# A fused adaLN, attention and MoE block in which v is made inside the last q tile, with fillers between the modulation matmuls

**Profile.** The page is one execution under the profiler, slowest core; times in us unless marked ns, Lnnn a source line. Parts: engine busy times, 40 slices in busy tenths (PEclk is TensorE's granted clock), DMA queues, the critical chain, the costliest instruction groups (busy, mean ns, idle before and its releaser), DMA issues.

```text
span 328.0 us, 4766 instructions
## 1 busy us (share of the span) xinstructions
PE 307.0 (94%) x1749; PEld 162.4 (50%) x1749; DVE 220.7 (67%) x360; ACT 167.5 (51%) x325; POOL 100.2 (31%) x123
## 2 busy tenths in 40 slices
PE   7999999969999999999999999999969799999991
PEld 3544234324334334343343343345446699999990
DVE  7677748857999999999899999534577313222321
ACT  1132328756887887878878878756211032111110
POOL 6326749544999200000000000001007732222231
PEclk9799999998999999999999999999797799999998
DMA  7734333796543754346433542203004168010100
GB/s 231 262 97 147 113 80 99 243 313 154 180 141 79 268 178 137 93 130 179 142 81 136 179 131 54 78 2 130 0 18 160 61 171 272 25 31 32 34 27 27
DMA packets 25072, 40.30 MB, mean 123 GB/s; under 512 B 3349, under 2 KB 16949, under 8 KB 24922
## 3 DMA queue, kind: packets, MB, share of 16 engines
q1 hardware_dynamic: 22490, 32.00, 31.4%
q0 software_dynamic: 2560, 8.01, 8.0%
HBM read 29.88 MB, written 10.26 MB: 122 GB/s over the span
## 4 chain that ended last, share of the span: by engine, by line
PE 84%; DVE 7%; DMA 3%; issue 2%; ACT 2%; POOL 1%; SPq 0%; POOLq 0%; DVEq 0%; ACTq 0%
PE bank L1159 20%; PE bank L1187 18%; PE max_pair L1148 10%; PE max_pair L1411 9%; PE bank L1426 8%; PE bank L1044 3%; DVE sb_negmax L798 2%; PE bank L1062 2%; DMA sb_qx<-sb_shift_rows 2%; PE max_pair L1015 2%; PE bank L1372 2%; DMA sb_experts<-wmod_in 1%; PE bank L1053 1%; PE max_pair L1208 1%; PE bank L1068 1%
## 5 line engine op out<-in xcount | busy, mean ns | idle before, releaser
L798 DVE TENSOR_REDUCE sb_negmax<-max_pair 128x2 f32<-128x1024 f32 x128 | 151.3, 1220 | 23.6 <-PE max_pair L1148 23.6
L679 ACT ACTIVATE sb_probs<-bank 128x512 f32<-128x512 f32 x256 | 133.8, 602 | 36.6 <-PE bank L1159 36.3
L1159 PE MATMUL bank<-sb_qx,sb_kx 64*128 64x512 f32 x256 | 89.3, 470 | 4.1 <-DMA sb_qx<-sb_shift_rows 3.0
L1159 PEld LDWEIGHTS bank<-sb_qx,sb_kx 64*128 64x128 f32 x256 | 36.0, 185 | 74.3 <-ACT sb_probs L679 62.1
L1187 PE MATMUL bank<-sb_probs,sb_vx 128*18 128x512 f32 x512 | 68.6, 608 | 0.5
L1148 PE MATMUL max_pair<-sb_kx,sb_qx 62*128 62x512 f32 x256 | 57.8, 435 | 0.5 <-DVE sb_negmax L798 0.4
L539 POOL TENSOR_TENSOR sb_rstd<-sb_rstd,sb_minus_half 128x4 f32<-128x4 f32 x2 | 2.1, 1028 | 135.5 <-DVE sb_rstd L750 135.5
L1148 PEld LDWEIGHTS max_pair<-sb_kx,sb_qx 62*128 62x128 f32 x256 | 25.4, 187 | 14.9 <-issue 4.7
L707 ACT ACTIVATE sb_late<-max_pair 128x512 f32<-128x512 f32 x16 | 9.6, 597 | 41.1 <-PE max_pair L1411 41.1
L1411 PE MATMUL max_pair<-sb_attn,sb_experts 128*128 128x128 f32 x256 | 29.8, 275 | 0.6 <-DVE sb_attn L969 0.6
L1411 PEld LDWEIGHTS max_pair<-sb_attn,sb_experts 128*128 128x128 f32 x256 | 29.5, 192 | 1.0 <-issue 0.7
(11 more groups left out here) (170 smaller groups left out, 274.3 us busy)
## 6 DMA issues: line engine op xcount, KB each, us to landing
sb_experts<-w_in SPq DMA_DIRECT2D x16, 1024.0 KB, 5.6
sb_qx<-qx_scratch SPq DMA_DIRECT2D x30, 128.0 KB, 2.3
qx_scratch<-sb_experts POOLq DMA_DIRECT2D x2, 1024.0 KB, 6.6
sb_kx<-kx_scratch SPq DMA_DIRECT2D x30, 64.0 KB, 2.0
qx_scratch<-sb_experts POOLq DMA_DIRECT2D x3, 512.0 KB, 4.2
routed_scratch<-sb_experts POOLq DMA_DIRECT2D x1, 1040.0 KB, 6.5
sb_probs<-routed_scratch SPq DMA_DIRECT2D x8, 130.0 KB, 2.8
sb_x<-x_in SPq DMA_DIRECT2D x2, 512.0 KB, 4.8
```

What stands on the lines that cost most here:

```text
L679: nc.scalar.activation(probs[:, j % 2, i, :], exp_bank[n % 3][:], ACT.Exp, scale=SCALE).then_inc(tile_taken, 1)
L798: nc.vector.tensor_reduce(negmax[:, g % 2, :, i, j], max_pair[n % 2][:], AX_X, ALU.max, negate=True).then_inc(slot_taken, 1)
L1159: nc.tensor.matmul(exp_bank[n % 3][:], kx[rows_h, g % SLOTS, j * P:(j + 1) * P].bitcast(F32R), qx[rows_h, g % SLOTS, i // HALVES, :].bitca ...
```

**Old kernel.**

| | before |
|---|---|
| device time, median of 3 | 326.91 us (326.46 to 327.65) |
| profiled execution, its own time | 329.7 us |
| its span | 328.0 us |
| PE busy | 307.0 us, 94% |
| DVE busy | 220.7 us, 67% |
| ACT busy | 167.5 us, 51% |
| POOL busy | 100.2 us, 31% |
| chain that ended last: PE | 84% |
| one row maximum on DVE (L798), mean | 1220 ns, x128 |

**Computes.**

```python
mod = (silu(c) @ wmod).reshape(2, 6, 1, -1)          # sa, ca, ga, sb, cb, gb
h = layernorm(x) * (1 + ca) + sa
Q, K, V = h @ Wq.T + bq, h @ Wk.T + bk, h @ Wv.T + bv  # 32 q heads, 8 kv heads, head size 8
Q, K = rope(Q, K)
w = softmax(Q @ K.T / sqrt(8))                        # 512 x 512 per head and batch
x = x + ga * ((w @ V) @ Wo.T + bo)
h = layernorm(x) * (1 + cb) + sb
x = x + gb * moe_top1(h)                              # 8 experts, 128 tokens each, gelu
```

**Patch.** The 64 weight columns of v lie right behind those of q, so the last tile of a batch is projected with 128 rows instead of 64: the upper 64 rows are v, transposed, and its bias comes with the same bias column that ACT adds. PE then turns these 64 rows by four transposes (`turn_v`), and ACT copies them straight into the v array; `project_v` and POOL's `save_v` are gone. In the head, a filler matmul of 512 columns (`keep_clock`) stands after each of the first three of the four modulation results; the filler before the first transposes is gone, and of the two behind them one is left. The pieces between the first fourteen `max_scores` are put in another order, and the PSUM banks of the projections, rotations, transposes and of the first turned maxima are chosen anew.

```diff
         TILE_ROWS = [min(P, (HKV + HQ) * HD - n * P) for n in range(B_TILES)] * B
         Q_ROW = HKV * HD
-        PROJ_BANK = [4, 5, 4, 6, 4, 5]
-        ROT_BANK = [7, 5, 7, 7, 6, 4]
+        V_ROW = TILE_ROWS[-1]
+        assert V_ROW + HKV * HD == P and V_ROW % (P // 2) == 0
+        PROJ_BANK = [4, 5, 4, 6, 7, 5]
+        ROT_BANK = [7, 5, 5, 6, 7, 5]
         ROWS_BANK = [7, 6]
         PLACE_BANK = [1, 7, 0]
-        V_BANK = [6, 5]
+        V_BANK = [4, 4]
+        TURN_BANK = 4
         X1_BANKS = ((4, 5), (1, 6))
-        X_BANK = [0, 1, 4, 5]
+        X_BANK = [0, 1, 6, 7]
...
-        bo_sb, bv_sb = early(D), early(HKV * HD)
+        bo_sb = early(D)
-        v_words = [w[:, 0:TB * HKV * HD] for w in b0_words[0]]
...
         var_done, rstd_done, xn_done = map(sem, ("var_done", "rstd_done", "xn_done"))
         xT_done, hT_by_dve, hT_by_act = map(sem, ("xT_done", "hT_by_dve", "hT_by_act"))
-        proj_done, v_proj_done, biased, rotated = map(
-            sem, ("proj_done", "v_proj_done", "biased", "rotated"))
-        rot_read, rot_copied, vx_done, v_copied = map(sem, ("rot_read", "rot_copied", "vx_done", "v_copied"))
+        proj_done, v_turned, biased, rotated = map(
+            sem, ("proj_done", "v_turned", "biased", "rotated"))
+        rot_read, rot_copied, vx_done = map(sem, ("rot_read", "rot_copied", "vx_done"))
         split_by_dve, split_by_pool = sem("split_by_dve"), sem("split_by_pool")
         kx_written = sem("kx_written")
...
                 sp.dma_start(bkq_sb[0:TILE_ROWS[n], n:n + 1],
                              bkq[n * P:n * P + TILE_ROWS[n]].rearrange("(p a) -> p a", a=1)).then_inc(bias_in, 16)
+            sp.dma_start(bkq_sb[V_ROW:, B_TILES - 1:B_TILES], bv.rearrange("(p a) -> p a", a=1)).then_inc(bias_in, 16)
             sp.dma_start(rot_sb, rope_rot).then_inc(rope_in, 16)
             sp.dma_start(cos_sb, rope_cos).then_inc(rope_in, 16)
...
             sp.dma_start(xres[:, TB:, :], x_v[:, TB:, :]).then_inc(x_in[1], 16)
             sp.dma_start(wmod_sb[:, :, 2 * D:], wmod_v[:, :, 2 * D:]).then_inc(wmod_rest_in, 16)
-            sp.dma_start(bv_sb[:], bv.rearrange("(a n) -> a n", a=1).to_broadcast([P, HKV * HD])).then_inc(vo_bias_in, 16)
             sp.dma_start(bo_sb[:], bo.rearrange("(a n) -> a n", a=1).to_broadcast([P, D])).then_inc(vo_bias_in, 16)
             sp.dma_start(wo_sb[:], wo_t.rearrange("(c p) n -> p c n", p=P)).then_inc(wo_in, 16)
...
-            def save_v(b):
-
-                pool.wait_ge(v_copied, b + 1)
-                dst = v_cols[:, b * HKV:(b + 1) * HKV, :, 0:HD]
-                for k in range(TB):
-                    nc.gpsimd.tensor_tensor(
-                        dst[:, :, k, :],
-                        v_words[b][:, k * HKV * HD:(k + 1) * HKV * HD].rearrange("p (h d) -> p h d", h=HKV),
-                        bv_sb[:].rearrange("p (h d) -> p h d", h=HKV), ALU.add).then_inc(vx_done, 1)
-
-            pool.wait_ge(consts, 3)
-            pool.wait_ge(vo_bias_in, 32)
             pool.wait_ge(rope_in, 48)
             for n in range(1, 6):
-                if n in (2, 4):
-                    save_v(n // 2 - 1)
                 r = TILE_ROWS[n]
                 biased_w, turned_w = (w[0:r, :] for w in tile_words[n])
...
             pool.wait_ge(rows_in, 16)
-            pool.wait_ge(vo_bias_in, 32)
+            pool.wait_ge(vo_bias_in, 16)
             sign = ga_bo[:].rearrange("p b d -> p (b d)")
             for m in (0, 3):
...
             def add_bias(n):
-                r = TILE_ROWS[n]
+                r = P
                 act.wait_ge(proj_done, n + 1)
                 if n == 0:
-                    act.wait_ge(bias_in, 16 * B_TILES)
+                    act.wait_ge(bias_in, 16 * (B_TILES + 1))
                 nc.scalar.activation(tile_words[n][0][0:r, :], bank[PROJ_BANK[n]][0:r, :], ACT.Identity,
                                      bias=bkq_sb[0:r, n % B_TILES:n % B_TILES + 1]).then_inc(biased, 1)
...
             def copy_v(b):
-                act.wait_ge(v_proj_done, b + 1)
-                act.wait_ge(split_by_dve, PARTS)
-                nc.scalar.copy(v_words[b], bank[V_BANK[b]][:, 0:TB * HKV * HD]).then_inc(v_copied, 1)
+                act.wait_ge(v_turned, b + 1)
+                if b == 0:
+                    act.wait_ge(consts, 3)
+                nc.scalar.copy(v_cols[:, b * HKV:(b + 1) * HKV, :, 0:HD].rearrange("p h k d -> p k h d"),
+                               bank[V_BANK[b]][:, 0:TB * HKV * HD].rearrange("p (k h d) -> p k h d", k=TB, h=HKV)
+                               ).then_inc(vx_done, 1)
             modulate(0, 1)
...
             copy_rotated(1)
             add_bias(2)
+            modulate(1, 0)
+            copy_rotated(2)
+            modulate(1, 1)
             copy_v(0)
-            copy_rotated(2)
-            modulate(1, 0)
-            modulate(1, 1)
             add_bias(3)
             add_bias(4)
             act.wait_ge(first_turned, 1)
-            nc.scalar.copy(shift_rows[:, 0, :], last_bank[0:PARTS * G * TB, 0:P]).then_inc(first_shift, 1)
+            nc.scalar.copy(shift_rows[:, 0, :], bank[TURN_BANK][0:PARTS * G * TB, 0:P]).then_inc(first_shift, 1)
+            add_bias(5)
             copy_rotated(3)
-            add_bias(5)
             copy_rotated(4)
             copy_v(1)
...
                                                 wmod_sb[:, k, m * D + c * P:m * D + (c + 1) * P],
                                                 silu[:, k, :], start=(k == 0), stop=(k == DC - 1))
+                    if (m, c) != (1, DC - 1):
+                        keep_clock(1)
             last.then_inc(mod_done, 1)
...
             def project(n, chunks=range(DC)):
-                b, r, lo = n // B_TILES, TILE_ROWS[n], n % B_TILES * P
+                b, r, lo = n // B_TILES, P, n % B_TILES * P
                 for c in chunks:
                     last = nc.tensor.matmul(bank[PROJ_BANK[n]][0:r, :], wkqv_sb[:, c, lo:lo + r],
...
                     last.then_inc(proj_done, 1)
-            def project_v(b, tiles=range(TB)):
-                for t in tiles:
-                    for c in range(DC):
-                        s0 = b * T + t * P
-                        last = nc.tensor.matmul(bank[V_BANK[b]][:, t * HKV * HD:(t + 1) * HKV * HD],
-                                                hT[:, c, s0:s0 + P], wkqv_sb[:, c, (HQ + HKV) * HD:],
-                                                start=(c == 0), stop=(c == DC - 1))
-                if t == TB - 1:
-                    last.then_inc(v_proj_done, 1)
+            def turn_v(b):
+
+                pe.wait_ge(biased, B_TILES * (b + 1))
+                words = tile_words[B_TILES * (b + 1) - 1][0]
+                for t in range(TB):
+                    last = nc.tensor.transpose(bank[V_BANK[b]][:, t * HKV * HD:(t + 1) * HKV * HD],
+                                               words[V_ROW:, t * P:(t + 1) * P], ident[V_ROW:, V_ROW:])
+                last.then_inc(v_turned, 1)
             def rotate(n):
...
                     last.then_inc(rows_done, 1)
+            transpose_x(0)
             keep_clock(1)
-            transpose_x(0)
-            keep_clock(2)
             pe.wait_ge(wkqv_in, 16)
-            pe.wait_ge(rope_in, 48)
             pe.wait_ge(hT_by_dve, 1)
             pe.wait_ge(hT_by_act, 1)
...
             project(1, [0])
             pe.wait_ge(mod_saved, 2)
+            pe.wait_ge(rope_in, 48)
             rotate(0)
             project(1, [1])
...
                 if piece == 0:
                     project(2, [1])
-                elif piece < 3:
-                    project_v(0, range(2 * piece - 2, 2 * piece))
+                elif piece == 1:
+                    transpose_x(1)
+                elif piece == 2:
+                    pe.wait_ge(rot_copied, 1)
+                    rotate(2)
                 elif piece == 3:
-                    rotate(2)
-                elif piece == 4:
-                    pe.wait_ge(rot_copied, 1)
-                    transpose_x(1)
-                elif piece < 7:
-                    if piece == 5:
+                    turn_v(0)
+                elif piece < 6:
+                    if piece == 4:
                         pe.wait_ge(hT_by_act, 3)
-                        pe.wait_ge(v_copied, 1)
-                    project(3, [piece - 5])
-                elif piece == 7:
-                    project(4, [0])
+                        pe.wait_ge(vx_done, 1)
+                    project(3, [piece - 4])
+                elif piece < 8:
+                    project(4, [piece - 6])
                 elif piece == 8:
-                    project(4, [1])
+                    pe.wait_ge(rot_copied, 2)
+                    project(5, [0])
                 elif piece == 9:
-                    project(5, [0])
-                    pe.wait_ge(first_shift, 1)
+                    project(5, [1])
                     rotate(3)
                 elif piece == 10:
```

(15 more changed lines are left out.)

**Effect.** Faster: a run takes 1.0% less time than it did.

The kernel with the change took 323.88 us (median of 5, 323.08 to 326.38) beside 327.65 us (median of 5, 326.46 to 328.1) for the kernel before: a ratio of 0.9896, with a 95% interval of 0.9847 to 0.9945. The profiled execution took 326.38 us, its span was 324.7 us against 328.0 us. PE was busy 302.9 us (307.0 before), POOL 98.1 us (100.2). Each trace is one execution, and both took longer than their kernel's median (329.7 us beside 327.65, 326.38 us beside 323.88), with a granted TensorE clock of 0.971 and 0.976 on average, so they are compared with one another and not with the medians.

A forecast was written before the change was run, and what follows sets the result against it. PE was taken to bound the kernel between 22 and 49 us. The stretch saves 2.6 us, with nothing from the head or the later wait: 326.9 - 2.6 = 324.3 us, range 321.8 to 326.8 us.

The forecast's parts named there:

- v's passes cost 4.0 us on the path, the two turns at most 1.1 us: Between 22 and 49 us on PE: v's passes, about 4.0 us, give way to two turns of at most 0.55 us each.
- The order around it loses 0.3 us: Around batch 1's projection: shorter 0.73 us wait, but DVE's pace and ACT's copy of v; together 0.3 us lost.
- the stretch's 2.6 us: Between 22 and 49 us, where PE bounds the kernel: the whole saving forecast there, about 2.6 us.
- The head neither gains nor loses: Head: fillers hold the clock, modulation ends near 11.6 instead of 8.8 us, first projection starts within 0.3 us of before.
- The later wait for the maxima rows moves along unchanged: After the stretch: the 3.0 us wait hangs on a queue that PE's progress sets off, so it shifts without changing.

**Why the prediction came out right, and where its steps missed.**

The prediction said 324.3 us, from PE's passes alone (2.6 us less than 326.9); 323.88 us were measured, beside 327.65 us for the kernel before. The main cause is the one that it named: PE's own order sets the time until the first exponential, and the passes of v left that order. (The first row maximum stands here for PE's first matmul of the first pass of scores, the first exponential for PE's first matmul of the second pass; a group's maxima are turned when PE transposes them.) Between the first row maximum and the first exponential the change took 26.94 us down to 23.53 us. With the sixteen passes for each batch put back into the changed kernel (and v's bias left out), this stretch grew again to 26.54 us, so 3.01 of the 3.41 us are v's; the other 0.40 us belong to the rest of the change.

That this reaches the device time was shown with the chunks of expert weights loaded two groups later, so that they do not fall on the transfers that the next groups wait for: the changed kernel then took 320.59 us, the same with the passes put back 323.26 us, and the kernel before with the same later loads 324.55 us, while the rest after the first exponential was 273.0, 273.6 and 272.7 us. With the weights at their old place the device time does not show it: there the kernel with the passes put back took 323.31 us, as little as the changed one.

GpSimd, which lost its adds, is no cause: with eight such adds put back the kernel took 323.27 us. The new fillers in the head are not the main cause either, though less surely: put into the kernel before alone they gave a ratio of 1.0003, and with the old ones the changed kernel kept its short stretch (23.56 us), but its median of 325.67 us was no gain in the ratio (0.9996), and only at an equal granted clock was it 1 to 2 us faster than the kernel before.

Step by step:

- *v's passes cost 4.0 us on the path, the two turns at most 1.1 us.* The first holds; the second was too large. A turn of 64 rows takes 0.33 us from start to start, two about 0.7 us, because a transpose of 64 columns had been priced by one of 128. 4.0 - 0.7 = 3.3 us, and the stretch showed 3.41.
- *The order around it loses 0.3 us.* In sum this did not come. With the passes put back into the new order, PE's wait ahead of batch 1's projection was 0.15 us, so the order does shrink it; behind the turns it is 0.76 us, for ACT's copy of v, as long as the 0.73 us for ACT's modulation in the kernel before. With the step above, the stretch's 2.6 us were 0.8 us too few.
- *The head neither gains nor loses.* It gained. The prediction had the clock held by the fillers, and it was: 1.00 from 6.4 to 13.0 us, where before it was 0.72 and 0.82. But it let the modulation end at 11.6 us and the transposes at 12.7; they ended at 11.05 and 11.98 us, so the first projection began 0.74 us and the first row maximum 0.66 us earlier. Of this, 0.2 us are the modulation's start, at 6.56 instead of 6.75 us; the narrow matmuls with their three fillers took 4.5 us, where the prices of the prediction give 4.85 us. The six traces with the new fillers have the first row maximum at 21.47 to 22.04 us, the three with the old ones at 22.12 to 23.07 us. Whether the device time has this gain, the timed runs can't tell: the fillers alone in the kernel before gave a ratio of 1.0003 (0.9957 to 1.0049).
- *The later wait for the maxima rows moves along unchanged.* This wait did, nearly: PE waited 2.97 us for the third group's rows before and 2.82 us after, although the queue that brings them is held by a small store behind a 1 MB chunk of weights for 8.2 us (52.74 to 60.94) instead of 4.6 us (58.21 to 62.78). What the prediction put at nothing lies one group earlier. From the turn of the second group's maxima to that of the third's PE needed 10.72 us before and 11.63 us after, with two new waits, 0.60 us for the second group's maxima rows and 0.27 us for a row maximum on VectorE. GpSimd's store of k rows, which was issued 1.71 us ahead of these maxima rows, is now issued together with them. The first two lines are of the kernel before, the others of the kernel after:

```profile
52.81 1.28 POOL L493 DMA_DIRECT2D kx_scratch<-sb_experts  x2 [0.30 <-POOL sb_experts L490]
54.52 2.24 SPq L353 DMA_DIRECT2D sb_qx<-sb_shift_rows  x2
```

```profile
50.43 1.27 POOL L481 DMA_DIRECT2D kx_scratch<-sb_experts  x2 [0.30 <-POOL sb_experts L478]
50.45 1.26 SPq L355 DMA_DIRECT2D sb_qx<-sb_shift_rows  x2
56.65 0.49 PE L1149 MATMUL bank<-sb_qx,sb_kx 64*128 64x512 f32 x1 [0.60 <-DMA sb_qx<-sb_shift_rows]
```

In the three traces in which both are issued within 0.02 us of one another PE waits 0.4 to 0.8 us for these rows, in the other six not at all. The 1 MB chunk is not what gave the 0.8 us back: with the later loads the changed kernel still needed 27.5 us from the first exponential to the turn of the fourth group's maxima and the kernel before 26.7 us. The Trainium skill's page "DMA: Bandwidth & Descriptors", section "Issuing engines are not separate DMA queues", says that transfers of all issuing engines share the same sixteen DMA engines and interleave; the traces fit that, since the rows came late and the small store took longer once GpSimd's stores had moved against them.

So the stretch and the head gained 0.8 and 0.66 us more than forecast, and 0.8 us were given back later: the two traces are 3.3 us apart, 0.7 us more than the 2.6 us of the prediction. That the time came within 0.4 us of it is in part luck: the misses went against one another, and the kernel before itself had medians of 327.65, 326.5 and 325.95 us in three sets of runs.

What stays open is the size of the later part in a given execution. In the six traces with the weights at their old place, the time from the first exponential to the end lay between 273.0 and 279.7 us, with the same instructions on PE. With v's passes put back and the weights at their old place it was 273.0 us, although that kernel's first exponential was 3.57 us later than the changed one's. Two things made that up: the wait for the maxima rows was gone, and the last stage ran at a higher clock. The granted clock in ten microseconds of the same code, first in the kernel before, then in that kernel (after start and end come the length and the busy times of PE, its weight loads, DVE, ACT and POOL; the third last number is the clock):

```profile
231.30:241.30 10.00, 9.22 (x48) 4.95 (x44) 4.96 (x16) 2.55 (x6) 0.00 (x0) 0.83 0.00 0
```

```profile
228.30:238.30 10.00, 9.22 (x55) 6.18 (x52) 5.98 (x21) 2.47 (x6) 0.00 (x0) 1.00 0.00 0
```

From the turn of the last maxima to the end the kernel before and the changed one need 116.7 us, that kernel 113.3 us. The clock is not the kernel's alone: at an average of 0.974 the kernel before took 327.11 and 327.16 us, at 0.991 to 0.992 in the same set of runs 323.17 to 323.99 us. No run held the clock of the last stage fixed, so one trace for each kernel can't tell what of it comes from the kernel.

**What to carry to other kernels.**

Where one engine's own order fills a stretch, count the passes that leave it and price what replaces them by a row of the same width; then the earlier start of what follows can be forecast, but not yet the device time. A gain ahead of a burst of transfers is safe only up to that burst: read the queue behind which the next needed rows stand, and which stores of other engines the earlier start puts beside them, and before two kernels are compared in time, take the burst out of both. A kernel with one part undone can show the same time for other reasons, so compare the traces at fixed marks (here the first exponential), not only the ends, and compare timed runs at an equal granted clock where the clock varies.

**What the runs showed of the hardware.**

A small VectorE operation waited out one of GpSimd's. The VectorE subtraction that splits the maxima (128 x 16) took 0.22 us in the kernel before, and 1.12 us in the changed kernel, where it ended with GpSimd's multiplication that had begun earlier. VectorE and GpSimd in the changed kernel (start, length in us, engine, line, operation):

```profile
33.63 1.12 DVE L803 TENSOR_TENSOR sb_negparts<-sb_negmax,sb_negparts 128x16 f32<-128x16 f32 x1
```

```profile
33.45 1.27 POOL L474 TENSOR_TENSOR sb_experts<-sb_experts 64x512 f32<-64x512 f32 x1 [3.88 <-DMA qx_scratch<-sb_experts]
```

The first ends at 34.75, the second at 34.72 us. With the passes put back it was 1.21 us (35.43 to 36.64), beside a GpSimd multiplication from 35.35 to 36.61. The Trainium skill's page "SBUF — State Buffer", section "Who interferes with whom", says that a VectorE instruction with two SBUF inputs contends with a GpSimd instruction that reads SBUF, over a shared pair of ports that is an exclusive lock; these two pairs agree with it. Whether the two meet depends on where GpSimd stands: the kernel before had the stall too (1.19 us) with the new fillers in its head and with the later loads, and PE then waited 0.4 us for it. In the changed kernel PE's turn of the first maxima started at 34.81 us, right behind the stalled subtraction, 1.27 us after the start of the projection before it, where the same projection one piece earlier had left PE after 1.06 us: about 0.2 us lost.

TensorE's clock fell to half (0.50 from 8.7 to 10.7 us in the kernel before) after the sixteen matmuls of two columns that make the modulation, although PE counted as busy for 3.94 of the 4.00 us from 6.70 to 10.70. The kernel before, the clock again third from the end:

```profile
8.70:10.70 2.00, 2.00 (x4) 0.81 (x4) 1.23 (x4) 0.00 (x0) 0.73 (x1) 0.50 1.00 352
```

With the same head and the later loads it fell only from 10.7 us on (0.52 until 14.0 us). With a filler of 512 columns after each of the first three groups of four such matmuls it stayed at full, 1.00, in all six traces. The Trainium skill's page "TensorE: Matmul & The Clock Gate", section "What's actually happening", names two levels, 1.2 and 2.4 GHz, and says that a monitor picks between them by how busy PE has lately been; 0.50 and 1.00 in these stretches are those two levels, while PE's busy share in the profile did not announce the fall.
